# A vision tower layer on one core: embedding products issued chunk by chunk, and the last groups' FFN steps in another order

### Which function is being tuned?

```
h = concat([cls, patches(x) @ W_lin.T + b_lin]) + pos        # 32 x 37 x 256
n = layernorm(h)
V = n @ Wv;  K = exp(n @ Wk)
S = cumsum(K * V) / (cumsum(K) + 1e-6)                       # over the 37 tokens
h = h + (S * sigmoid(n @ Wq)) @ Wc
q = act_quant(layernorm(h))                                  # 8-bit steps per token
u = q @ weight_quant(w1).T                                   # 1024 wide, weights -1, 0, 1
y = silu(depthwise_conv1d(u, width 3) + conv_b)              # along the tokens
h = h + act_quant(y) @ weight_quant(w2).T
```

### What was edited?

1. **Embedding.** `embed_part(g, j, k0, k1)` issues the products of the chunks k0 to k1 - 1 alone. Those of groups 0 and 1, tiles 0 and 1, are issued as the chunks arrive, among the transposes of x, and in another order of tiles. The chunk order of the ring and the pairs of its first eleven uses change; from there the uses go round robin again. `keep_busy` in front of the first transposes goes from 22 to 28 products, those among the transposes of x from 18, 8 and 12 to one of 8, and the 4 before the first sum are gone. DVE copies the second banks of channel 0 before it regroups channel 1.
2. **POOL.** The regrouping of half 1 waits until both tiles of group 0 are normalised. `first_keys(0)` goes behind tile 2 of group 1.
3. **Group 1.** Tile 1 is summed and its moments are taken before k of group 0; the statistics of the weights go behind them on DVE; `hnT` of group 1 goes ahead of the first two chunks of half 1 on PE, and ACT copies both chunks behind it. `residual(0)` goes ahead of `keys_sum(1)`.
4. **Middle.** `attn_out(1)` and `hnT` of group 2 go ahead of group 0's first hidden blocks, on ACT the copy too; on DVE `residual(1)` and its moments go ahead of `conv_sides(0, ..)`, and `token_scales(1)` behind all of them. Group 1's blocks 0 and 2 have their right tap by PE, not 1 and 3.
5. **End.** `hidden_to_channels(3, 0)` and `(3, 1)`, with their convolution on ACT, go ahead of group 2's way back to tokens and its silu; `conv_sides(3, 2)` goes ahead of `hidden_max(2, 0)` and `(3, 3)` ahead of `(2, 1)`; `ffn_down(1)` goes behind `hidden_to_channels(3, 3)`, and group 3's way back to tokens ahead of `rounded_to_channels(2, 1)`.

```
...
     NPAIR = 4
-    BY_PE = ((1, 3), (1, 3), (1, 3), ())
+    BY_PE = ((1, 3), (0, 2), (1, 3), ())
...
-        return ("emb1" if (g, j) == (1, 1) else "emb2" if j == 2 else "emb01", g)
+        return ("emb2" if j == 2 else "emb01", g)
...
-    ring = [("lin", 0), ("lin", 1)] + [("x", 0, k) for k in range(4)] + [("pos",), ("x", 0, 4), ("x", 0, 5)]
-    ring += tiles("emb", 0) + [("emb01", 1), ("wsum",), ("hnT", 0), ("emb1", 1), ("k", 0), ("v", 0), ("emb2", 1)]
-    ring += [("q", 0), ("x", 1, 0), ("x", 1, 1), ("hnT", 1), ("k", 1), ("x", 1, 2), ("x", 1, 3), ("v", 1)]
+    ring = [("lin", 0), ("lin", 1), ("x", 0, 0), ("x", 0, 1), ("pos",), ("emb01", 0), ("x", 0, 2), ("x", 0, 3), ("emb01", 1)]
+    ring += [("x", 0, 4), ("x", 0, 5), ("hnT", 0), ("wsum",), ("k", 0), ("emb2", 1), ("v", 0)]
+    ring += [("q", 0), ("hnT", 1), ("x", 1, 0), ("x", 1, 1), ("k", 1), ("x", 1, 2), ("x", 1, 3), ("v", 1)]
     ring += tiles("wc", 0) + [("x", 1, 4), ("x", 1, 5)]
     ring += [("q", 1), ("emb01", 2), ("xqT", 0)] + [("emb2", 2)] * (NT[2] > 2) + each("up", 0)
-    ring += [("f1", 0, 0), ("f1", 0, 1)] + tiles("wc", 1) + [("hnT", 2), ("f1", 0, 2), ("k", 2), ("f1", 0, 3)]
+    ring += tiles("wc", 1) + [("hnT", 2), ("f1", 0, 0), ("f1", 0, 1), ("k", 2), ("f1", 0, 2), ("f1", 0, 3)]
...
     ring += [("f1", 2, 0), ("f1", 2, 1), ("f1", 2, 2), ("xqT", 3), ("f1", 2, 3)] + each("up", 3) + tiles("q2_", 1)
-    ring += [("yT", 2, 0), ("f1", 3, 0), ("yT", 2, 1), ("f1", 3, 1)] + tiles("f2_", 1) + [("f1", 3, 2), ("yT", 2, 2), ("f1", 3, 3)]
-    ring += [("q2_01", 2)] + each("yT", 3) + [("q2_2", 2)] + tiles("f2_", 2) + tiles("q2_", 3) + tiles("f2_", 3)
-    pair_of = {key: n % NPAIR for n, key in enumerate(ring)}
-    before = {key: ring[n - NPAIR] for n, key in enumerate(ring) if n >= NPAIR}
+    ring += [("f1", 3, 0), ("f1", 3, 1), ("yT", 2, 0), ("yT", 2, 1), ("f1", 3, 2), ("yT", 2, 2), ("f1", 3, 3)]
+    ring += tiles("f2_", 1) + [("q2_01", 2)] + each("yT", 3) + [("q2_2", 2)] + tiles("f2_", 2) + tiles("q2_", 3) + tiles("f2_", 3)
...
+    first = [0, 1, 2, 3, 1, 0, 2, 3, 1, 2, 3]
+    pair_of = {key: first[n] if n < len(first) else (n - len(first) + 2) % NPAIR for n, key in enumerate(ring)}
+    before = {}
+    for n, key in enumerate(ring):
+        held = [other for other in ring[:n] if pair_of[other] == pair_of[key]]
+        before.update({key: held[-1]} if held else {})
...
         "lin": (lin_ok, n + 1), "x": (xT_ok, n * KF + key[-1] + 1 if what == "x" else 0),
-        "pos": (pos_t_ok, 1), "emb1": (h1_ok, two),
-        "emb01": (h1_ok, DONE[n] + (1 if n == 1 else min(2, NT[n]))), "emb2": (h1_ok, all_), "hnT": (hnT_ok, n + 1),
+        "pos": (pos_t_ok, 1),
+        "emb01": (h1_ok, two), "emb2": (h1_ok, all_), "hnT": (hnT_ok, n + 1),
         "k": (k_ok, n + 1), "v": (kv_ok, n + 1), "q": (tq_ok, n + 1),
...
         inv_root_tile(0, j)
...
+    pool.wait_ge(hn_ok, NT[0])
     regroup(1, 0)
...
                      0.0).then_inc(tap2_zero, 1)
-    first_keys(0)
     inv_root_tile(1, 2)
     normalise_tile(1, 2)
+    first_keys(0)
     gate(0)
...
         pe.wait_ge(busy_ok, 1)
-        keep_busy(pair(("lin", 0)), 22)
+        keep_busy(pair(("lin", 0)), 28)
         pe.wait_ge(ident_ok, 1)
...
             ps = take(("x", half, k))
-            if half == 0 and k % 2 == 0:
-                keep_busy(ps, (18, 8, 12)[c])
+            if half == 0 and k == 0:
+                keep_busy(ps, 8)
             pe.wait_ge(regrouped if half else patches_ok, c + 1)
...
         t0, n = TILES[g][j]
-        ps = take(emb_key(g, j)) if j != 1 or g == 1 else pair(("emb01", g))
-        if g == 0 and j == 0:
-            keep_busy(ps, 4)
+        ps = take(emb_key(g, j)) if j != 1 else pair(("emb01", g))
         for copied in (xT_ok, xTv_ok):
...
         last.then_inc(emb_ps, 1)
...
+    def embed_part(g, j, k0, k1):
...
+        t0, n = TILES[g][j]
+        ps = take(("emb01", g)) if (j, k0) == (0, 0) else pair(("emb01", g))
+        for copied in (xT_ok, xTv_ok):
+            pe.wait_ge(copied, k1)
+        for k in range(k0, k1):
+            last = nc.tensor.matmul(ps[:n, j, :D], xT[:, k, FIRST[g] * L + t0:FIRST[g] * L + t0 + n], linT[:, k, :],
+                                    start=(k == 0), stop=(k == KF - 1))
+        if k1 == KF:
+            last.then_inc(emb_ps, 1)
...
     transpose_lin()
-    transpose_x(0, 0, 4)
+    transpose_x(0, 0, 2)
     spread_positions()
+    embed_part(0, 0, 0, 2)
+    embed_part(0, 1, 0, 2)
+    transpose_x(0, 2, 4)
+    embed_part(1, 0, 0, 2)
+    embed_part(1, 1, 0, 2)
     transpose_x(0, 4, KF)
-    pe.wait_ge(lin_ok, 2)
-    embed(0, 0)
-    embed(0, 1)
-    embed(1, 0)
+    embed_part(0, 0, 2, 4)
+    embed_part(0, 1, 2, 4)
+    embed_part(0, 0, 4, KF)
+    embed_part(0, 1, 4, KF)
+    embed_part(1, 0, 2, KF)
+    embed_part(1, 1, 2, KF)
+    to_channels(0, "hnT", hn, hn_ok, hnT_ps)
     weight_sum()
     pe.wait_ge(attn_w_in, 48)
-    to_channels(0, "hnT", hn, hn_ok, hnT_ps)
-    embed(1, 1)
     project(0, "k", wk_sb, k_ps)
+    embed(1, 2)
     project(0, "v", wv_sb, v_ps)
-    embed(1, 2)
     project(0, "q", wq_sb, q_ps)
+    to_channels(1, "hnT", hn, hn_ok, hnT_ps)
     transpose_x(1, 0, 2)
-    to_channels(1, "hnT", hn, hn_ok, hnT_ps)
     project(1, "k", wk_sb, k_ps)
...
         ffn_up(0, j)
+    attn_out(1)
+    to_channels(2, "hnT", hn, hn_ok, hnT_ps)
     hidden_to_channels(0, 0)
     hidden_to_channels(0, 1)
-    attn_out(1)
-    to_channels(2, "hnT", hn, hn_ok, hnT_ps)
+    project(2, "k", wk_sb, k_ps)
     hidden_to_channels(0, 2)
-    project(2, "k", wk_sb, k_ps)
     hidden_to_channels(0, 3)
...
+    hidden_to_channels(3, 0)
+    hidden_to_channels(3, 1)
     hidden_to_tokens(2, 0)
-    hidden_to_channels(3, 0)
     hidden_to_tokens(2, 1)
-    hidden_to_channels(3, 1)
-    ffn_down(1)
     hidden_to_channels(3, 2)
...
     hidden_to_channels(3, 3)
+    ffn_down(1)
     rounded_to_channels(2, 0)
-    rounded_to_channels(2, 1)
     for j in range(NT[3]):
         hidden_to_tokens(3, j)
+    rounded_to_channels(2, 1)
     rounded_to_channels(2, 2)
...
-    collect_x(0, 0, 4)
+    collect_x(0, 0, 2)
     act.wait_ge(pos_ps, 1)
...
     nc.scalar.copy(pos_t[:, 2, :], pair(("pos",))[:, 0, D:2 * D]).then_inc(pos_t_ok, 1)
-    collect_x(0, 4, KF)
+    collect_x(0, 2, KF)
     weight_sums()
...
     query_tanh(0)
-    collect_x(1, 0, 1)
     act.wait_ge(q_ps, 1)
     evacuate(("hnT", 1), hnT_ps, 2, hnT(1), hnT_ok)
-    collect_x(1, 1, 2)
+    collect_x(1, 0, 2)
     round_weights(w2_sb, 1, w2r_d)
...
         collect_up(0, j)
+    act.wait_ge(q_ps, 2)
+    evacuate(("hnT", 2), hnT_ps, 3, hnT(2), hnT_ok)
     conv_middle(0, 0)
     conv_middle(0, 1)
-    act.wait_ge(q_ps, 2)
-    evacuate(("hnT", 2), hnT_ps, 3, hnT(2), hnT_ok)
+    keys_exp(2)
     conv_middle(0, 2)
-    keys_exp(2)
     conv_middle(0, 3)
...
+    conv_middle(3, 0)
+    conv_middle(3, 1)
     silu(2, 0)
-    conv_middle(3, 0)
+    conv_middle(3, 2)
     silu(2, 1)
-    conv_middle(3, 1)
-    scale_down(1)
-    conv_middle(3, 2)
     silu(2, 2)
     conv_middle(3, 3)
+    scale_down(1)
     collect_rounded(2, 0)
-    collect_rounded(2, 1)
     silu(3, 0)
     silu(3, 1)
+    collect_rounded(2, 1)
     collect_rounded(2, 2)
...
     regroup(0)
+    dve.wait_ge(xT_zero, 1)
+    collect_second_bank(0, 0, 2)
     regroup(1)
-    dve.wait_ge(xT_zero, 1)
-    collect_second_bank(0, 0, 4)
     regroup(2)
-    collect_second_bank(0, 4, KF)
+    collect_second_bank(0, 2, KF)
     for t in (mv, mv2, cmax, amax2):
...
+    tile_moments(1, 0)
+    tile_moments(1, 1)
     dve.wait_ge(wsum_ps, 1)
...
     nc.vector.reciprocal(wscale[:, :], wmean[:, :]).then_inc(wscale_ok, 1)
-    tile_moments(1, 0)
-    tile_moments(1, 1)
     tile_normalise(1, 0)
-    key_values(0)
     tile_normalise(1, 1)
-    running_sum(0)
     tile_moments(1, 2)
     nc.vector.tensor_scalar(nmean1[:, 2:3], mv[:, 2, 0:1], -1.0, None, ALU.mult).then_inc(nm1_ok, 1)
+    key_values(0)
+    running_sum(0)
     keys_sum(0)
...
     running_sum(1)
+    residual(0)
     keys_sum(1)
-    residual(0)
     second_moments(0)
...
     first_moments(2)
+    residual(1)
+    second_moments(1)
     conv_sides(0, 0)
     conv_sides(0, 1)
-    residual(1)
-    second_moments(1)
     conv_sides(0, 2)
+    conv_sides(0, 3)
     token_scales(1)
-    conv_sides(0, 3)
...
     embed_add(3, 0)
+    embed_add(3, 1)
     keys_reciprocal(2, 0)
-    embed_add(3, 1)
     keys_reciprocal(2, 1)
...
     conv_sides(3, 1)
+    conv_sides(3, 2)
     hidden_max(2, 0)
     hidden_tile_scale(2, 0)
-    conv_sides(3, 2)
+    conv_sides(3, 3)
     hidden_max(2, 1)
     hidden_tile_scale(2, 1)
-    conv_sides(3, 3)
     hidden_max(2, 2)
...
     hidden_steps(2)

```

### What does the profiler show before the change?

How to read it: one execution, slowest core, us unless ns; L and a number is a source line. 1 busy time by engine, 2 the same in 40 slices (tenths; PEclk the granted TensorE clock), 3 DMA queues, 4 the chain that set the end, 5 groups by cost and what they waited for, 6 DMA issues and landing times.

```text
span 151.8 us, 2495 instructions
## 1 busy us (share of the span) xinstructions
PE 129.8 (86%) x864; PEld 104.5 (69%) x864; DVE 108.8 (72%) x237; ACT 96.0 (63%) x138; POOL 61.0 (40%) x85
## 2 busy tenths in 40 slices
PE   6599999899599999888999977979999479946960
PEld 4388788698476678475687646779969249935850
DVE  0037515747913969969799999986987996997960
ACT  3036572452699924474892289797898874985900
POOL 7010003575840348353244854057704710035650
PEclk9999999999999999999999999999999999999997
DMA  4999999008300150000000000002000000000233
GB/s 143 276 256 329 404 303 253 34 0 70 72 0 0 33 107 0 2 4 2 0 0 0 0 0 4 0 0 62 4 0 0 0 4 0 0 0 0 82 92 92
DMA packets 8468, 9.98 MB, mean 66 GB/s; under 512 B 4958, under 2 KB 7240, under 8 KB 8328
## 3 DMA queue, kind: packets, MB, share of 16 engines
q1 hardware_dynamic: 8368, 9.75, 24.1%
q10 hardware_dynamic: 88, 0.08, 0.2%
HBM read 7.56 MB, written 1.21 MB: 58 GB/s over the span
## 4 chain that ended last, share of the span: by engine, by line
PE 48%; DVE 17%; ACT 15%; issue 8%; DMA 6%; POOL 4%; SPq 0%; ACTq 0%; DVEq 0%; POOLq 0%
PE pair L559 14%; PE pair L577 10%; DMA x_flat<-in_x_dram 6%; PE pair L611 4%; DVE y L1114 3%; PE pair L672 3%; PE pair L587 3%; DVE amax L1131 2%; ACT w2q L930 2%; ACT up L866 2%; ACT xT L801 2%; PE pair L548 2%; ACT y L841 2%; PE pair L634 2%; PE pair L641 2%
## 5 line engine op out<-in xcount | busy, mean ns | idle before, releaser
L559 PE MATMUL pair<-linT,xT 128*128 128x256 f32 (+2 forms) x120 | 27.3, 381 | 0.8 <-DVE xT L1027 0.5
L559 PEld LDWEIGHTS pair<-linT,xT 128*128 128x128 f32 (+2 forms) x120 | 21.4, 182 | 5.5 <-DVE h L1082 0.9
L437 POOL TENSOR_SCALAR act<-act,inv,round_half 128x1024 f32<-128x1024 f32 (+2 forms) x8 | 9.5, 1192 | 16.1 <-DVE inv L1150 15.0
L1074 DVE RECIPROCAL krec<-ksum 128x222 f32<-128x222 f32 (+1 forms) x8 | 15.7, 1981 | 0.1
L841 ACT ACTIVATE y<-pair,cb_sb,cw_sb 128x370 f32<-128x370 f32 (+1 forms) x24 | 13.9, 620 | 2.5 <-PE pair L622 2.5
L1114 DVE SCALAR_TENSOR_TENSOR y<-pair,cw_sb,y 128x360 f32<-128x360 f32 (+1 forms) x24 | 12.2, 537 | 3.0 <-ACT y L841 2.4
L511 PE MATMUL pair<-busy 128*128 128x256 bf16 x84 | 12.5, 311 | 1.2 <-DVE busy L1195 1.2
L622 PE MATMUL pair<-ident,up 128*128 128x128 f32 (+2 forms) x80 | 10.9, 269 | 2.5 <-ACT up L866 1.8
L866 ACT ACTIVATE up<-pair,step 128x1024 f32<-128x1024 f32 (+2 forms) x9 | 9.5, 1120 | 5.5 <-PE pair L611 5.5
L404 POOL TENSOR_SCALAR cen<-h,nmean 128x256 f32<-128x256 f32 (+2 forms) x10 | 4.6, 474 | 19.2 <-DVE var L1048 19.2
L622 PEld LDWEIGHTS pair<-ident,up 128*128 128x128 f32 (+2 forms) x80 | 8.8, 141 | 5.0 <-ACT up L866 2.2
(11 more groups left out here) (126 smaller groups left out, 309.3 us busy)
## 6 DMA issues: line engine op xcount, KB each, us to landing
x_flat<-in_x_dram SPq DMA_DIRECT2D x6, 576.0 KB, 12.0
up<-in_L_ffn_w_dram SPq DMA_DIRECT2D x1, 1024.0 KB, 12.7
act<-in_L_ffn_w_dram SPq DMA_DIRECT2D x1, 1024.0 KB, 15.1
out_dram<-o_sb SPq DMA_DIRECT2D x8, 112.0 KB
lin_sb<-in_L_tok_W_lin_dram SPq DMA_DIRECT2D x1, 768.0 KB, 6.8
wk_sb<-in_L_attn_Wk_dram SPq DMA_DIRECT2D x1, 256.0 KB, 10.5
wv_sb<-in_L_attn_Wv_dram SPq DMA_DIRECT2D x1, 256.0 KB, 10.6
wq_sb<-in_L_attn_Wq_dram SPq DMA_DIRECT2D x1, 256.0 KB, 11.0
```

Of the source, the lines that this page charges most:

```text
L559: last = nc.tensor.matmul(ps[:n, j % 2, :D], xT[:, k, FIRST[g] * L + t0:FIRST[g] * L + t0 + n], linT[:, k, :], start=(k == 0), stop=(k == ...
L1074: nc.vector.reciprocal(krec(g)[:, d, :], ksum(g)[:, d, :]).then_inc(krec_ok, 1)
```

### What were the times without the change?

| | |
|---|---|
| median of 2 runs | 155.51 us (154.27 and 156.76) |
| the profiled execution, its own time | 153.6 us |
| its span, first to last instruction | 151.8 us |
| granted clock of TensorE, mean | 0.994 |
| busy, share of the span | PE 86%, PEld 69%, DVE 72%, ACT 63%, POOL 40% |
| moved by DMA | 9.98 MB, over half of the engines' time only in the first 27 us |

### What was predicted before the run?

A chain across engines, not PE alone, bounds the kernel: ACT in the opening, PE and DVE in the middle. Gains 3.0 + 1.1 + 1.7 = 5.8 us gave 147.8 (profiled) or 149.7 (median), taken as 148.8; range 145.8 to 152.4.

### Faster or slower?

The kernel now needs 4.2% less time.

The changed kernel takes 147.81 us (median of 11 runs, 146.99 to 151.32) against 154.72 for the kernel before in the runs beside it (10 runs, 153.42 to 156.76): a ratio of 0.9575, 95% interval 0.9534 to 0.9615. The profiled execution took 147.73 us and its span is 145.3, where before had 153.6 and 151.8: 5.9 us less by its own time, 6.5 by its span.

The account below looks back on a forecast made before the run.

Parts of the forecast that it names:

- First sum: Opening: DVE reads the first tile's embedding sum at about 22.4 us; chunking by itself doesn't bring it forward.
- Tile (0,1): Opening: with POOL's regrouping held back, group 0's second tile is normalised at 27.4 us, where it was 28.15.
- k of group 0: Opening on PE: starts at 28.4 us, not 31.05, as tile (1,1) no longer stands in front; 2.6 gained.
- Group 1's normalisations: Opening on DVE: two fall under POOL's regroupings and both pay the stall, about 1.5 us each.
- ACT chain and group 2's embedding: Opening's close: of 4.2 us gained at group 1's hnT copy, 3.0 remain; group 2's embedding at 50.6, not 53.58.
- The middle: Group 2's hnT copy 2.0 us earlier, DVE's k times v 0.9 later; 1.1 us gained, between -0.9 and 2.0.
- The end: Last group: two DVE idle times go, 2.1 us, PE's ffn_down(2) gives about 1.5; 1.7 us gained, between 1.0 and 2.1.
- rival B: The end doesn't move, as group 2's way back waits for pairs; gain 4.1 us, about 150.5; chance 0.18 with another rival.
- The stores: End: SP's queue of stores follows POOL, whose third rounding moves by 1.1 us; last store 5 to 6 us earlier.
- Rival C: Opening: fewer warm-ups drop TensorE to 1.2 GHz until 27 us, costing 15.7 us; about 163 us; chance 0.06.

Follow-up runs that it names:

- e_whole_w: Changed kernel with each tile's embedding products issued together once all chunks are in xT, warm-ups filling the opening's waits; 149.69 us, ratio to before 0.9727.
- e_nohold: Changed kernel without POOL's wait for group 0's normalised tiles ahead of the regrouping of half 1; 150.05 us, ratio to before 0.9671.
- e_clip: Changed kernel with w2's rounding to signs on ACT moved behind half 1's last two chunks and group 1's tanh; 148.22 us, ratio to before 0.9512.
- e_open: Kernel before with only the opening of the change (parts 1 to 3); 152.54 us, ratio to before 0.9889.
- e_mid: Kernel before with only the middle of the change (part 4, embed_add(3, 1) also moved ahead); 154.14 us, ratio to before 0.9908.
- e_clip2: Changed kernel with w2's rounding behind the copy of group 0's tokens and tile (1,2) normalised by DVE; 150.27 us, ratio to before 0.9718.
- e_warm: Changed kernel with 18 warm-up products instead of 8 ahead of the first x transposes; 147.78 us, ratio to before 0.9551.
- e_end: Kernel before with only the end of the change; 153.46 us, no ratio given.
- e_best: e_clip2 with PE's idle stretches filled by more warm-ups (18 for 8, 28 for 20, 5 and 7); 146.61 us, ratio to before 0.9518.
- e_cold: Changed kernel without any warm-up product in the opening (28 and 8 removed); 149.85 us, ratio to before 0.9555.

### Why was the prediction right, and where it missed?

- **First sum**, 22.4 said: 22.40. Chunking doesn't bring it forward; e_whole_w has it 1.55 earlier.
- **Tile (0,1)**, normalised at 27.4 said: 27.14. The stall went as said, and e_nohold brought it back.
- **k of group 0**, 28.4 said: 28.34. That chunks are needed for it was right (e_whole_w, 29.64).
- **Group 1's normalisations.** I charged 1.5 each; they took 1.10 and 1.49, and tile (1,2)'s embedding was only ready at 32.6, so little of the stall counted. Against that POOL's normalisation took 1.39, not the 0.56 of my term. The two misses cancel, by luck: hnT(1) at 36.78, 36.6 said.
- **ACT chain and group 2's embedding**, 50.6 said: 50.51, with ACT as the bound (1.33 us idle on PE). e_clip took the rounding of w2 out of this chain, and the embedding came 1.49 closer to hnT(1).
- **The middle**, 1.1 said: 1.09. The copy of hnT(2) gained 1.88 (2.0 said), DVE's k times v was, in the times of before, at 76.35 (76.5 said). At hnT(3) I said 1.4 and it was 1.09, and alone the part is worth 0.73.
- **The end**, 1.7 said: 1.42. DVE's maxima of the last group came 2.1 earlier, as said. PE's `ffn_down(2)` came 0.9 earlier and not 1.5 (141.10 before, 136.00 now, less the 4.16 from in front). It and the last transposes set the end, and DVE then waits 1.03 for them. Group 2's way back did wait 0.43 for DVE to free its pair, as in rival B, and the 0.54 for which DVE waits for ACT stands behind that:

```profile
122.84 0.44 PE L651 MATMUL pair<-ident,y 128*128 128x128 f32 x2 [0.43 <-DVE q2T L1192]
```

- **The stores.** I let SP's queue follow, and 0.87 us of the difference of spans is a long issue that comes and goes. The three stages bring 3.07 + 1.09 + 1.42 = 5.58, where 5.8 was said. That the executions' own times are 5.87 apart is in part luck: the 0.87 is in it, and 0.6 more outside of the span goes the other way.
- **Rival C**, the clock: here a step failed. I argued from one execution, in which PE stood for 1.63 us and the clock held, that it holds, and priced a fall at 15.7 us for good. Neither is so. It falls in some executions of most kernels here, and a fall cost 1.2 and 1.6 us in the end (e_open, e_mid), 0.3 to 0.8 ahead of it, 1.7 behind group 0 (e_nohold) and 1.4 to 3.5 in the opening (e_clip2, e_clip). And on balance it worked for the change, not against it: the new end leaves PE no idle time of 2 us. The medians moved 6.9 us, 1.1 more than the sum of 5.8, and the estimate above puts 0.7 of it down to the clock, for which my sum has nothing.

### What carries over to other kernels?

Follow the shift from mark to mark: a gain upstream was carried to the end in full where each later stage waited for the moved one, and half lost where DVE was late by itself. Work brought forward in pieces is worth what it takes away from behind (here tile (1,1), done before k of group 0 is due), not what it does for its first consumer, which may even wait longer. Look at idle stretches of PE as a risk and not as a loss of their length alone, and read the granted clock of several executions before arguing from one.

### What did the runs show of the hardware?

- The granted clock fell to 1.2 GHz after idle stretches of PE of 1.04 and 0.61 us, one behind the other (e_open, e_warm), 1.18 (e_clip, ahead of the first x transposes), 1.55 (e_nohold) and 2.2 (e_open, e_mid, e_end), and in other executions with stretches of the same length it didn't: 1.12 in after, 1.93 in e_warm and 2.20 in before.
- The rise of the clock varies as well: the same 28 products at the start took 4.55 us in e_warm and 5.98 in e_best. The Trainium skill (TensorE: Matmul & The Clock Gate, Part 1) has the point of this transition vary between runs of one kernel, and the traces agree.
- The profile's granted clock reads 1.00 in the first 6 us of before although the warm-ups there take 0.222 us and not 0.118: the level at the start isn't in that number. Two of e_cold's executions had clocks of 0.999 and 1.000 and were its longest.
- DVE and POOL slow each other both ways: DVE's normalisation took 0.85 to 1.56 us instead of 0.41 beside a POOL regrouping, and POOL's 1.39 instead of 0.56 beside a DVE scan with two inputs from SBUF. For DVE, POOL's wait shows the cause: 0.41 with it, 1.56 without (e_nohold). The Trainium skill (GPSIMD Engine Reference, section 8, Key points) has POOL contend with DVE instructions that use two ports or have two inputs in SBUF. The scan is of the second kind, and its row agrees; whether the normalisation is of the first, no row shows.
